# Spreading a row over the partitions: four TensorE transposes or two transfers through device memory

### Which function is being tuned?

```python
Xw = X @ Wv + bv
sj = Xw @ aw[:d, 0]
si = Xw @ aw[d:, 0]
e = jax.nn.leaky_relu(sj[:, None, :] + si[:, :, None] + ab[0], negative_slope=0.2)
alpha_matrix = A * jnp.exp(e)
transition = alpha_matrix / (jnp.sum(alpha_matrix, axis=-1, keepdims=True) + 1e-12)
for k in range(3):
    H = H + Xk @ Wk[k] + bk[k]
    Xk = jnp.einsum('bij,bjd->bid', transition, Xk)
x = layernorm(x + relu(H))
# layer 1: weight = adj * exp(q k^T), rows normalised, times v; x = layernorm(x + that)
```

### What does the change do?

The row of `si` is made in another way for graphs 2 to 15. SyncE stores column `D+1` of `u0` to device memory (512 separate floats), waits for it to land, and loads the row back to all 128 partitions into a new tile `si_row`. The transposes (`si_rows`) leave the regular step and stay in the first two, for graphs 0 and 1. ScalarE's Prelu reads `si_row` and waits for `si_loaded`. In ScalarE's order the first two Prelus and the first Exp now stand behind the copies `x1t_hi` and no longer ahead of them.

```diff
--- before.py
+++ after.py
@@ -17,6 +17,7 @@
     E = D + 2
     NEG_SLOPE = 0.2
     EPS = 1e-5
+    SI_FIRST = 2
     assert (N, D) == (512, 256)
 
     ctx = ExitStack()
@@ -118,6 +119,9 @@
         m_raw = x1_bv_flat[:, 0:C * (D + 1)].rearrange("p (c n) -> p c n", c=C)
         dots = p_hi[:, :, :].rearrange("p t n -> p (t n)").rearrange("p (s d) -> p s d", d=D)
 
+        si_row = sb("si_row", [P, N])
+        si_dram = nc.dram_tensor("si_rows", (2, N), f32, kind="Internal").ap()
+
         ps = [ctx.enter_context(nc.psum_tensor(f"bank{i}", [P, N], f32)) for i in range(8)]
 
         SCORES = [ps[0], ps[2], ps[7], ps[1]]
@@ -146,6 +150,7 @@
         wqk_loaded, w1_loaded = sem("wqk_loaded"), sem("w1_loaded")
         adj_loaded, x_loaded, xt_loaded = sem("adj_loaded", 2), sem("x_loaded", 2), sem("xt_loaded", 2)
         out_stored = sem("out_stored")
+        si_stored, si_loaded = sem("si_stored"), sem("si_loaded")
 
         consts_made = sem("consts_made")
         w12_hi_made, w0s_hi_made = sem("w12_hi_made"), sem("w0s_hi_made")
@@ -207,6 +212,12 @@
 
             def loads(self, k):
                 return 16 * ((self.it + k) // 2 + 1)
+
+            def si_by_dma(self, k):
+                return self.it + k >= SI_FIRST
+
+            def si_rows(self, k):
+                return 16 * (self.it + k - SI_FIRST + 1)
 
             def stores(self, k):
                 return 16 * (self.it + k + 1)
@@ -278,6 +289,14 @@
                     load_xt(at.slot(2), at.graph(2))
                     wait(sp, r_ready, at.tile(0, T - 1))
                     load_x(at.slot(2), at.graph(2))
+                if at.live(1) and at.si_by_dma(1):
+                    row = si_dram[at.slot(1)]
+                    wait(sp, u0_ready, at.done(1))
+                    sp.dma_start(row.rearrange("(t p) -> p t", p=P),
+                                 u0[:, at.slot(1), :, D + 1], allow_slow_non_contiguous=True).then_inc(si_stored, 16)
+                    sp.wait_ge(si_stored, at.si_rows(1))
+                    wait(sp, leaky_ready, at.done(0))
+                    sp.dma_start(si_row[:, :], row.rearrange("(o n) -> o n", o=1).to_broadcast([P, N])).then_inc(si_loaded, 16)
                 if at.is_step(B):
                     rows = out[B - 1].rearrange("(p t) d -> p t d", t=T)
                     for half in range(2):
@@ -491,7 +510,6 @@
                     ty1(at, t)
                 xw(at, (3,))
                 pv(at, 0)
-                si_rows(at)
                 pv(at, 1)
                 x1_transposes(at)
                 pv(at, 2)
@@ -626,10 +644,13 @@
                 def leaky(t):
 
                     if at.live(2):
-                        if t == 0:
+                        si = si_row if at.si_by_dma(2) else SI
+                        if t == 0 and at.si_by_dma(2):
+                            wait(act, si_loaded, at.si_rows(2))
+                        elif t == 0:
                             wait(act, si_done, at.done(2))
                         wait(act, alpha_lo_ready, at.tile(1, t))
-                        act.activation(alpha[:, t, :], SI[:, :], ACT.Prelu, bias=u0[:, s2, t, D:D + 1],
+                        act.activation(alpha[:, t, :], si[:, :], ACT.Prelu, bias=u0[:, s2, t, D:D + 1],
                                        alpha=NEG_SLOPE).then_inc(leaky_ready, 1)
 
                 def exp_alpha(t):
@@ -637,20 +658,15 @@
                         wait(act, leaky_ready, at.tile(2, t))
                         act.activation(alpha[:, t, :], alpha[:, t, :], ACT.Exp).then_inc(exp_ready, 1)
 
-                if at.live(0):
-                    leaky(0)
-                    leaky(1)
-                    exp_alpha(0)
                 if at.live(1):
                     for c in range(C):
                         wait(act, x1t_done, at.chunk(1, c))
                         if c == 0:
                             wait(act, scores_done, at.done(0))
                         act.activation(x1t_hi[:, c, :], X1T[c][:, :], ACT.Copy).then_inc(x1t_hi_ready, T // C)
-                if not at.live(0):
-                    leaky(0)
-                    leaky(1)
-                    exp_alpha(0)
+                leaky(0)
+                exp_alpha(0)
+                leaky(1)
                 if at.is_step(-2):
                     xw_tile(2)
                     xw_tile(3)
```

### Where does the old version spend its time?

How to read it: one execution, slowest core, us unless ns; L and a number is a source line. 1 busy time by engine, 2 the same in 40 slices (tenths; PEclk the granted TensorE clock), 3 DMA queues, 4 the chain that set the end, 5 groups by cost and what they waited for, 6 DMA issues and landing times.

```text
span 636.0 us, 12162 instructions
## 1 busy us (share of the span) xinstructions
PE 615.5 (97%) x4240; PEld 571.7 (90%) x4240; DVE 535.5 (84%) x1376; ACT 310.5 (49%) x643; POOL 362.5 (57%) x455
## 2 busy tenths in 40 slices
PE   4899999999999999999999999999999999999995
PEld 3798899999999999999999999999999999999984
DVE  5688898887888979898897888978788897978886
ACT  1436255453645545365454635455365454635534
POOL 1639176482846828376482746738375582834742
PEclk9999999999999999999999999999999999999998
DMA  8510210404003040210404013040310404010001
GB/s 278 210 33 2 100 35 1 166 1 165 2 31 137 1 166 2 105 63 1 166 2 166 1 43 125 1 167 0 125 42 2 166 2 166 1 64 38 35 2 66
DMA packets 12350, 45.74 MB, mean 72 GB/s; under 512 B 1536, under 2 KB 3584, under 8 KB 10240
## 3 DMA queue, kind: packets, MB, share of 16 engines
q1 hardware_dynamic: 12288, 44.97, 19.5%
HBM read 36.57 MB, written 8.39 MB: 71 GB/s over the span
## 4 chain that ended last, share of the span: by engine, by line
PE 87%; DVE 7%; ACT 2%; issue 1%; DMA 1%; POOL 1%; SPq 1%; POOLq 0%; DVEq 0%; ACTq 0%
PE bank L338 40%; PE bank L384 12%; PE bank L306 7%; PE bank L386 6%; PE bank L327 4%; PE bank L323 4%; PE bank L322 4%; PE bank L456 2%; PE bank L457 2%; PE bank L460 2%; PE bank L444 2%; DVE p_lo L687 1%; DVE shared L744 1%; DMA x_bv<-in_bk_dram 1%; PE bank L397 1%
## 5 line engine op out<-in xcount | busy, mean ns | idle before, releaser
L338 PE MATMUL bank<-y_hi,alpha_hi 128*128 128x256 f32 (+1 forms) x512 | 144.9, 283 | 2.7 <-POOL alpha_lo L1044 2.2
L338 PE MATMUL bank<-y_hi,alpha_lo 128*128 128x256 f32 (+1 forms) x512 | 144.6, 282 | 0.0
L338 PE MATMUL bank<-y_lo,alpha_hi 128*128 128x256 f32 x512 | 144.2, 282 | 0.0
L988 POOL TENSOR_SCALAR var<-mv 128x2 f32<-128x2 f32 x64 | 18.7, 292 | 175.0 <-DVE mv L840 158.8
L338 PEld LDWEIGHTS bank<-y_hi,alpha_hi 128*128 128x128 f32 x512 | 97.4, 190 | 4.8 <-POOL alpha_lo L1044 2.6
L1044 POOL TENSOR_TENSOR alpha_lo<-alpha,alpha_hi 128x512 fp32r<-128x512 f32 x63 | 97.6, 1549 | 5.3
L338 PEld LDWEIGHTS bank<-y_hi,alpha_lo 128*128 128x128 f32 x512 | 97.2, 190 | 0.6
L338 PEld LDWEIGHTS bank<-y_lo,alpha_hi 128*128 128x128 f32 x512 | 97.4, 190 | 0.0
L595 ACT ACTIVATE xw<-bank 128x256 f32<-128x256 f32 x64 | 24.4, 381 | 122.0 <-PE bank L384 118.7
L338 PE MATMUL bank<-v_hi,p_hi 128*128 128x258 f32 x256 | 74.9, 292 | 0.2 <-DVE p_lo L687 0.2
L338 PE MATMUL bank<-v_hi,p_lo 128*128 128x258 f32 x256 | 72.4, 283 | 0.0
(11 more groups left out here) (118 smaller groups left out, 1785.9 us busy)
## 6 DMA issues: line engine op xcount, KB each, us to landing
adj_sb<-in_adj_t_dram SPq DMA_DIRECT2D x16, 1024.0 KB, 6.1
xt<-in_x_t_dram SPq DMA_DIRECT2D x16, 512.0 KB, 6.9
x_sb<-in_x_dram SPq DMA_DIRECT2D x16, 512.0 KB, 4.9
out_dram<-shared SPq DMA_DIRECT2D x15, 512.0 KB, 3.0
shared<-in_w_all_dram SPq DMA_DIRECT2D x3, 256.0 KB, 4.7
out_dram<-shared SPq DMA_DIRECT2D x2, 256.0 KB, 2.0
x_bv<-in_bk_dram SPq DMA_DIRECT2D x1, 384.0 KB, 7.2
shared<-in_wq_bq_dram SPq DMA_DIRECT2D x1, 257.0 KB, 7.0
```

The lines of the kernel that those rows point to most:

```text
L338: last = pe.matmul(dst[:, 0:y.shape[-1]], a[:, j, nodes(t)], y[:, j, :], start=(j == 0 and n == 0), stop=(j == T - 1 and n == 2))
```

### How fast was the old version?

| | |
|---|---|
| median of 3 runs | 638.19 us (637.99 to 638.94) |
| profiled execution, its own time | 637.75 us |
| its span in the profile | 636.0 us |
| TensorE busy | 615.5 us (97%) |
| VectorE busy | 535.5 us (84%) |
| GpSimd busy | 362.5 us (57%) |
| ScalarE busy | 310.5 us (49%) |
| mean granted TensorE clock | 0.997 |
| chain that ended last: TensorE / VectorE / ScalarE / DMA | 87% / 7% / 2% / 1% |

### What was predicted before the run?

TensorE was taken to bound the kernel, busy for 97% of the span. The late row was to lengthen each of 14 steps by 1.3 us, 18 us in all: 638.2 + 18 is 656 us, range 629 to 686.

### Faster or slower?

The kernel now needs 21.3% more time.

| | before | after |
|---|---|---|
| median | 638.57 us (4 runs) | 775.0 us (4 runs, 772.92 to 776.42) |
| profiled execution, its own time | 637.75 us | 772.92 us |
| its span | 636.0 us | 771.1 us |
| TensorE busy | 615.5 us (97%) | 644.3 us (84%) |
| mean granted TensorE clock | 0.997 | 0.909 |

The kernel is slower: the ratio of the times is 1.2127, with a 95% interval of 1.2095 to 1.216. That is 136 us, or 9.7 us for each of the 14 changed graphs. The forecast was 656 us with 686 as its upper end; the direction was right and the size was not.

The account below looks back on a forecast made before the run.

Parts of the forecast that it names:

- removed TensorE work counts in full: On TensorE, busy 97% of the span: taking out 56 transposes was to save 8.4 us, 0.6 us a graph.
- the row comes late and delays the next stages: ScalarE's Prelus and VectorE's residual tile 3 wait for the row; scores start near 359.5 instead of 358.2; slower, chance 0.72.
- The store's landing: SyncE's store of 512 4-byte pieces, behind the load of x issued at 345.04 that takes 4.9 us, lands near 351.
- slowly written pieces as the way upward: Small pieces of the store written slowly: row landing at 355.5 would give 684 us; each microsecond later costs 14 us.
- The load's landing: The 256 KB broadcast load, issued only once the store lands near 351, lands near 353.5.
- From the landing to the scores: ScalarE's queue about 5.4 us, or VectorE's residual about 4.4 us plus V products 1.4 us: scores about 6 us after landing.
- the traced step was to grow by 1.3 us: Each of 14 steps grows by 1.3 us instead of shrinking by 0.6 us, 18 us in all.

### Why was the prediction right in direction and wrong in size?

The main cause of the outcome: the row of `si` goes to device memory in pieces of 4 bytes, and such a store counts as landed only 8.5 us after its issue (mean of 14), although its last packet has been moved after 1.3 to 4.4 us. In the step whose load of x is issued at 363.93 us the row therefore reaches ScalarE 11.6 us after `u0` is complete, and the first Prelu starts 10.3 us later in the step than with the transposes. (The same step of the kernel before has its load of x at 345.04 us, 18.89 us earlier; what follows calls these two the traced step.) The queues behind it make TensorE wait 7.7 us a graph (108.0 us in 14 waits). With pieces of 16 bytes and all else as it is, the kernel took 679.5 us instead of 775.0; without the store, with the row taken from an input, 631.8 us.

**That removed TensorE work counts in full: right, though it was worth less than the prediction took.** The prediction took the 56 transposes for 8.4 us, 0.6 us a graph, from the busy time of their group. With the transposes gone and no store, one run took 631.8 us, against 639.0 us for the kernel before (13 runs from 636.9 to 640.4). By the two traces a step in the middle of the kernel fell from 37.99 to 37.55 us, which is 0.44 us a graph or 6.2 us for 14, and the spans fell from 636.0 to 630.0 us. The busy time of the group counts what overlaps its neighbours: in one step of the kernel before, the product behind the transposes started at 347.56, while they were at work until 347.81.

**That the row comes late and delays the next stages: right, and by the named way.** The prediction said that the residual of tile 3 stands behind the second multiply by the adjacency on VectorE and holds up the last two V products. Those are the products that wait in the trace.

**The store's landing: mis-sized, and this is the step that failed.** The prediction gave the store about 4.4 us from issue, as landing soon after the load of x ahead of it in the queue. It measured 8.5 us in the mean. With that load moved behind it, 8.4 us remained, and the last store, which had no such load ahead, took 8.1 us: the queue was not what the store waited for. The term was drawn from transfers of 256 KB and more with long rows; no store in the trace of before had 4-byte pieces, and the price of one can't be read from the price of the other. The prediction did name slowly written pieces as the way upward, with the row landing at 355.5, where its sum had 353.5. On the same scale the row of the traced step landed at 358.1 (377.02 less 18.89 us).

**The load's landing: low.** The prediction took 2.5 us, from rows that are stores of the output. The median of 14 loads was 4.1 us (3.1 us in the traced step). Loads of 256 KB were on the page before, with 4.5 to 7.5 us, though at the start of the kernel with others in flight.

**From the landing to the scores: 6 us forecast, 8.1 us measured** (377.02 to 385.09). The last two V products are twelve matmuls that started 0.21 us apart, where they had started 0.12 us apart: 2.7 us instead of 1.4. The multiply in front of the residual took 1.7 us, against 1.0 before.

**What the prediction left out: the clock.** TensorE idled from 375.6, its granted clock fell from 1.00 to 0.50 near 378, and it stayed there for the last two V products and the first 3 us of the scores. From the first of the scores to the next stage it was 6.9 us (385.09 to 392.00), where it had been 5.4 us (358.43 to 363.87): another 1.5 us.

So the traced step was to grow by 1.3 us; 4.6 us of later landing, 2.1 us on the way to the scores and 1.5 us in the scores make it 9.5 us. The scores of before started at 358.43, not at 358.2, which takes 0.2 us off. The step grew from 37.98 to 47.22 us, by 9.24 us. The mean over the 14 steps is (771.1 - 636.0) / 14 = 9.65 us.

The traces give the loss another way, against the kernel without the store, which has the same TensorE work. TensorE's idle time there was 630.0 - 610.6 = 19.4 us, and 771.1 - 644.3 = 126.8 us with the change, which is 107.4 us more. Its busy time was 644.3 us instead of 610.6, 33.7 us more, and the two make the 141.1 us between the spans. In the changed kernel TensorE was busy for 66.0 us in the 14 stretches that the change adds at a granted clock of 0.50, one in each step and some 7 to 10 us long; in the kernel without the store there is none of these. Half of 66.0 is 33.0 us, so the 33.7 us are explained as matmuls stretched by the lower clock. That is worked out from the traces; no run changed the clock alone.

The Trainium skill, "DMA: Bandwidth & Descriptors", section "Anatomy of one DMA — SWDGE (gpsimd) path", puts most of the fixed 2 us of a transfer that GpSimd issues into the receipt of the write and says that this "can cause a surprisingly long delay especially when the write target is HBM". The store here is issued by SyncE. The traces agree in kind and give a larger figure for 4-byte pieces, 4.0 to 7.1 us between the store's last packet and the next issue, against 0.4 to 1.5 us for 16-byte pieces; whether the receipt is what takes this time, no run here shows. The same page's "Specifications" say that transfers under 512 B are done as read-modify-write. Pieces of 4 and of 16 bytes are both under it, and they took 8.5 and 3.8 us here, so that class alone doesn't explain the difference between them.

What stays open: why 4 bytes cost so much more than 16. Widths between and beyond were not tried, nor other alignments, nor pieces of 4 bytes that lie apart in device memory. Each run with another store is a single one; the differences between the widths, 69 us and more, are far above the 3.5 us over which 13 runs of the kernel before spread.

### What carries over to other kernels?

Before a value leaves an engine for device memory, look at the width of a contiguous piece. A store of 512 single floats here held its semaphore for 8.5 us, and the same count of pieces four floats wide for 3.8 us. Judge a transfer by its completion, not by the data that the trace shows moving. When the consumer sits in the middle of in-order queues, count the lateness past the slack as a wait of the bounding engine, and then look at the clock behind the wait: here 107.4 us more idle time brought 33.7 us of slower matmuls with it. Freed TensorE time was kept here only where the replacement landed within the slack and didn't delay another load: with the row spread behind the load of x the kernel took 631.8 us, and with it ahead of the load of x_t 638.8 us, the same as before.

### What did the runs show of the hardware that was not expected?

- A store of 512 pieces of 4 bytes to device memory completes 8.5 us after issue, and one of 128 such pieces (512 bytes in all) 7.6 us after. With pieces of 16 bytes it is 3.8 us for 512 and 3.7 us for 128. The last store, with no load of x_t or x in its step, took 8.1, 7.3, 2.8 and 1.4 us in the same order.
- During the last 4.0 to 7.1 us of the store of 512 pieces of 4 bytes no packet of it was moved, and in the traced step the DMA engines had no work and 0 GB/s. With 16-byte pieces that time was 0.4 to 1.5 us.
- The granted clock fell from 1.00 to 0.50 near 378, after TensorE had been idle since about 375.6, and came back near 388, when TensorE had worked since 382.35. Over the kernel TensorE's busy time was 33.7 us longer than in the kernel without the store, a third as much as the idle time itself added.
